# A four-part graph network on one core: ScalarE's order in the message stage, a copied-out gather in the attention nodes, wide fp32 one-hots for the degrees, four input buffers in the mixing

### Which function is being tuned?

```
deg = segment_sum(ones, dst)                      # also counts by src
# attention (L0): alpha = softmax over the edges of a source node
out = segment_sum((h[dst] + edge_attr @ W_edge) * alpha, src).mean(heads) + bias
x = x + out;  h = relu(layernorm(x))
for i in range(4):                                # PNA (L1)
    msg  = concat(h[src], h[dst]) @ WM + bM
    s, mx, mn = segment_sum / max / min (msg, dst)
    mean = s / deg;  var = relu(segment_sum(msg*msg, dst)/deg - mean*mean);  std = sqrt(var)
    agg  = concat(mean, mx, mn, std, var, s)
    hu   = concat(h, agg, agg*amp, agg*att) @ WU + bU
    out  = leaky_relu(batchnorm(hu) @ Wmix + bmix, 0.01) + h
    h    = relu(batchnorm(out)) + h
```

### What does the change do?

It has four parts. (1) In the message stage the squared mean goes to a buffer of its own, `msq`, and ScalarE's order becomes square, second half of the scaling (one turn later than before), deviate (one turn later), squared mean, first half of the scaling, keep_u. (2) In the attention nodes ScalarE, not VectorE, picks the 12 columns out of the gathered rows, and it also copies the other 128 columns to `raw`, after which the gather's buffer is free; VectorE reads `raw`. (3) In the degrees the one-hots are made from fp32 instead of fp16 operands, and those for the high part in one broadcast tensor_tensor for four tiles (128x1568) instead of four tensor_scalar (128x392); TensorE takes them in that order. (4) In the mixing `hT` has four buffers instead of two, and loads may run four steps ahead.

```
+FREE_SOME = {"mix_mixed": 4, ...}        # it was among those that start at 2
 # pipeline() and Turn take body=2 or 4 turns in the loop; h4 = at % 4; slot4 counts every fourth

 # degrees
+        low, high = sb("low", [P, 2, TILES]), sb("high", [P, 2, TILES])
-                        V.tensor_tensor(hot_low[:, b], iota_h[:, 0:P]...broadcast_to([P, 2, HOTB, P]),
-                                        low_h[:, :, ...].unsqueeze(3).broadcast_to([P, 2, HOTB, P]),
-                                        ALU.is_equal).then_inc(low_made, 1)
-                        for j in range(HOTB):
-                            for n in range(2):
-                                V.tensor_scalar(hot_high[:, b, n, j, :], iota_h[:], high[n][:, ...], None,
-                                                ALU.is_equal).then_inc(hot, 1)
+                        V.tensor_tensor(hot_low[:, b], iota[:, 0:P]...broadcast_to([P, 2, HOTB, P]),
+                                        low[:, :, tiles].unsqueeze(3).broadcast_to([P, 2, HOTB, P]), ALU.is_equal).then_inc(low_made, 1)
+                        for n in range(2):
+                            V.tensor_tensor(hot_high[:, b, n], iota[:].unsqueeze(1).broadcast_to([P, HOTB, TILES]),
+                                            high[:, n, tiles].unsqueeze(2).broadcast_to([P, HOTB, TILES]), ALU.is_equal).then_inc(hot, 1)
 # TensorE
-                        for j in range(HOTB):
-                            for n in range(2):
-                                pe.wait_ge(hot, i * (2 * HOTS) + (b * HOTS + 2 * j + n + 1))
+                        for n in range(2):
+                            pe.wait_ge(hot, i * 4 + (2 * b + n + 1))
+                            for j in range(HOTB):

 # attention_nodes, VectorE
-                def pick(t, link):
-                    dve.wait_ge(got_in[t.h], t.slot(16 * WB))
-                    V.tensor_copy(acc[:, t.h]..., got[:, t.h, :, 2 * D:S0W]).then_inc(sems("atn_picked"), 1)
                 def add_edge(t, link):
                     dve.wait_ge(sems("atn_edge_made"), t.n())
-                    link(V.tensor_tensor(heads[:], got[:, t.h, :, 0:2 * D]..., psW[:]..., ALU.add))
+                    dve.wait_ge(used, t.n() + 2)
+                    link(V.tensor_tensor(heads[:], raw[:, t.h]..., psW[:]..., ALU.add))
                     V.sem_inc(sems("atn_edge_used"), 1)
-                    V.sem_inc(used, 1)
-                node_pipeline(dve, ..., [(1, add_edge, 1), (0, pick, 0), (1, sum_heads, ...), (2, normed, ...)])
+                node_pipeline(dve, ..., [(1, add_edge, 1), (1, sum_heads, ...), (2, normed, ...)])
 # ScalarE
+                def pick(t, link):
+                    act.wait_ge(got_in[t.h], t.slot(16 * WB))
+                    act.wait_ge(x_used, t.n())
+                    nc.scalar.copy(acc[:, t.h]..., got[:, t.h, :, 2 * D:S0W]).then_inc(sems("atn_picked"), 1)
+                    act.wait_ge(sems("atn_edge_used"), t.n())
+                    act.wait_ge(sems("atn_picked"), t.n())
+                    nc.scalar.copy(raw[:, t.h], got[:, t.h, :, 0:2 * D]).then_inc(used, 1)
-                node_pipeline(act, None, [(0, copy_edge, 0), (1, store_xh, 0), ...])
+                node_pipeline(act, None, [(0, pick, 0), (0, copy_edge, 0), (1, store_xh, 0), ...])

 # pna_edges, ScalarE
                 def square_mean(t, link):
                     act.wait_ge(n_("mean0"), t.n())
-                    S.activation(zsq[:], mean0[:], ACT.Square).then_inc(n_("m2"), 1)
+                    S.activation(msq[:], mean0[:], ACT.Square).then_inc(n_("m2"), 1)
-                     [(lag, square, 0), (lag + 3, keep_u, 0), (lag, square_mean, 0), (lag + 1, lambda t, link: scale(t, link, 0), 0),
-                      (lag, deviate, 0), (lag + 1, lambda t, link: scale(t, link, 1), 0)])
+                     [(lag, square, 0), (lag + 2, lambda t, link: scale(t, link, 1), 0), (lag + 1, deviate, 0), (lag, square_mean, 0),
+                      (lag + 1, lambda t, link: scale(t, link, 0), 0), (lag + 3, keep_u, 0)])
 # VectorE
-                    link(V.tensor_tensor(agg[:, h, 4, :], agg[:, h, 4, :], zsq[:], ALU.subtract))
+                    link(V.tensor_tensor(agg[:, h, 4, :], agg[:, h, 4, :], msq[:], ALU.subtract))

 # pna_mix
-        hT, y, z = sb("hT", [P, 2, DC]), ...
+        hT, y, z = sb("hT", [P, 4, DC]), ...
-                    sp.dma_start(hT[:, t.h], ...).then_inc(hT_in[t.h], 16)
+                    sp.dma_start(hT[:, t.h4], ...).then_inc(hT_in[t.h4], 16)
-                    act.wait_ge(n_("mixed"), t.n())
+                    act.wait_ge(n_("mixed"), t.n() + 2)
```

More of the change, by code:

```diff
@@ L249 @@
             "pne_turned", "pne_scanned", "pne_slots_kept", "pne_agg", "pne_product_used", "pne_scaled", "pne_u_turned",
-            "mix_mixed", "mix_biased", "pno_made", "pno_multiplied",
+            "mix_biased", "pno_made", "pno_multiplied",
             "end_made", "end_turned", "end_summed", "hid_raw_used", "sum_turned", "sum_weighted", "sum_scanned", "sum_copied",
@@ L254 @@
             "cou_three_turned", "cou_three_copied", "cou_three_multiplied", "cou_three_used", "fin_got_used")
-FREE_SOME = {"ate_lane_used": 1, "ate_px_turned": 4, "ate_px": 8, "ate_scanned": 8, "ate_diff": 3,
+FREE_SOME = {"mix_mixed": 4, "ate_lane_used": 1, "ate_px_turned": 4, "ate_px": 8, "ate_scanned": 8, "ate_diff": 3,
              "pne_biased": 1, "pne_u_kept": 1, "pno_rows": 4}
@@ L301, with __init__, slot4, pipeline @@
 class Turn:
-    def __init__(self, rep, i, at, steps=STEPS):
-        self.rep, self.i, self.at, self.steps, self.h = rep, i, at, steps, at % 2
-        self.s = i * 2 + at
+    def __init__(self, rep, i, at, steps=STEPS, body=2):
+        self.rep, self.i, self.at, self.steps, self.body = rep, i, at, steps, body
+        self.h, self.h4, self.s = at % 2, at % 4, i * body + at
     def n(self, k=1):
-        return self.rep * (self.steps * k) + self.i * (2 * k) + (self.at + 1) * k
+        return self.rep * (self.steps * k) + self.i * (self.body * k) + (self.at + 1) * k
     def slot(self, k=16):
-        return self.rep * ((self.steps + 1 - self.h) // 2 * k) + self.i * k + (self.at // 2 + 1) * k
-def pipeline(eng, sem, parts, rep=0, steps=STEPS, peel=0):
+        return self.rep * ((self.steps + 1 - self.h) // 2 * k) + self.i * (self.body // 2 * k) + (self.at // 2 + 1) * k
+    def slot4(self, k=16):
+        return self.rep * (self.steps // 4 * k) + self.i * (self.body // 4 * k) + (self.at // 4 + 1) * k
+def pipeline(eng, sem, parts, rep=0, steps=STEPS, peel=0, body=2):
     total = steps * sum(k for _, _, k in parts)
     lag = max([peel] + [l for l, _, _ in parts])
-    turns = (steps - lag) // 2
-    per_turn = 2 * sum(k for _, _, k in parts)
+    turns = (steps - lag) // body
+    per_turn = body * sum(k for _, _, k in parts)
     link = Link(eng, sem, rep * total)
@@ L334, in time @@
                 before = link.n
-                turn = Turn(rep, i, t - l, steps)
+                turn = Turn(rep, i, t - l, steps, body)
                 turn.first = not inside and t - l < 2
@@ L344, in pipeline @@
         link.base, link.n = rep * total + done + i * per_turn, 0
-        time(lag, i, True)
-        time(lag + 1, i, True)
+        for t in range(body):
+            time(lag + t, i, True)
     link.base, link.n = rep * total, done + turns * per_turn
-    for t in range(lag + 2 * turns, steps + lag):
+    for t in range(lag + body * turns, steps + lag):
         time(t)
@@ L633, in degrees @@
         pb = lambda n, s: ctx.enter_context(nc.psum_tensor("deg_" + n, s, F32))
-        iota, iota_h = sb("iota", [P, TILES]), sb("iota_h", [P, TILES], mybir.dt.float16)
+        iota = sb("iota", [P, TILES])
         tri = sb("tri", [P, P])
@@ L640, in degrees @@
         part_i = sb("part_i", [P, TILES], I32)
-        high = [sb("high0", [P, TILES]), sb("high1", [P, TILES])]
         hot_low, hot_high = sb("hot_low", [P, 2, 2, HOTB, P], BF16), sb("hot_high", [P, 2, 2, HOTB, TILES], BF16)
-        low_h = sb("low_h", [P, 2, TILES], mybir.dt.float16)
+        low, high = sb("low", [P, 2, TILES]), sb("high", [P, 2, TILES])
         count = [pb("count0", [P, 512]), pb("count1", [P, 512])]
@@ L710, in _ @@
                 link(V.memset(ones[:], 1.0))
-                link(V.tensor_copy(iota_h[:], iota[:]))
                 link(V.tensor_copy(dst_f[:], dst_i[:]))
@@ L716, in _ @@
                     link(V.tensor_scalar(part_i[:], keys[:], P - 1, None, ALU.bitwise_and))
-                    link(V.tensor_copy(low_h[:, n, :], part_i[:]))
+                    link(V.tensor_copy(low[:, n, :], part_i[:]))
                     link(V.tensor_scalar(part_i[:], keys[:], 7, None, ALU.logical_shift_right))
-                    link(V.tensor_copy(high[n][:], part_i[:]))
+                    link(V.tensor_copy(high[:, n, :], part_i[:]))
                 link(V.memset(zero[:], 0.0))
@@ L724, in _ @@
                         dve.wait_ge(used, i * (2 * HOTS) + (b + 1) * HOTS)
```

(49 more changed lines are left out.)

### What does the profiler show before the change?

How to read it: one execution, slowest core, us unless ns; L and a number is a source line. 1 busy time by engine, 2 the same in 40 slices (tenths; PEclk the granted TensorE clock), 3 DMA queues, 4 the chain that set the end, 5 groups by cost and what they waited for, 6 DMA issues and landing times. The chain is left out here.

```text
span 10517.8 us, 136972 instructions
## 1 busy us (share of the span) xinstructions
PE 4965.7 (47%) x31837; PEld 3756.5 (36%) x31837; DVE 6008.6 (57%) x9564; ACT 2389.5 (23%) x7986; POOL 5863.6 (56%) x5492
## 2 busy tenths in 40 slices
PE   1556105875421377658865886488622244330000
PEld 0442003542210366446644664466512234220000
DVE  6449806867643577757775777577745556331111
ACT  0000003431110255425532554255400000000000
POOL 0769875546657655125522552255207767677777
PEclk9559555555555699879987998799855566555555
DMA  1650003448743444374437443744393345332222
GB/s 47 82 80 0 1 4 81 105 94 104 104 79 81 97 109 107 87 203 112 112 89 203 112 111 89 203 111 112 88 163 56 61 97 114 73 65 41 39 39 38
DMA packets 1516652, 944.78 MB, mean 90 GB/s; under 512 B 1136572, under 2 KB 1261336, under 8 KB 1515982
## 3 DMA queue, kind: packets, MB, share of 16 engines
q1 hardware_dynamic: 541266, 492.57, 16.8%
q0 software_dynamic: 175616, 187.21, 13.9%
q10 hardware_dynamic: 799680, 264.02, 10.7%
HBM read 673.69 MB, written 268.04 MB: 90 GB/s over the span
## 5 line engine op out<-in xcount | busy, mean ns | idle before, releaser
L133 POOL DMA_INDIRECT pne_z<-msg_table,pne_index x1176 | 1291.4, 1098 | 1885.4 <-DMA pne_index<-src_slots 1554.6
L1819 PE MATMUL pne_psH<-pne_w_agg,pne_agg 64*128 64x192 f32 x18816 | 1773.9, 346 | 467.5 <-DVEq L1954 467.5
L1819 PEld LDWEIGHTS pne_psH<-pne_w_agg,pne_agg 64*128 64x128 f32 x18816 | 1668.5, 202 | 681.4 <-DVEq L1954 514.8
L1858 ACT ACTIVATE pne_scaled<-pne_psH,slot_scal 128x64 f32<-128x64 f32 x4704 | 1001.5, 342 | 33.2 <-PE pne_psH L1819 33.0
L133 POOL DMA_INDIRECT deg_got<-att_src,deg_index x392 | 669.8, 1709 | 144.8 <-issue 122.7
L133 POOL DMA_INDIRECT hid_raw<-x,hid_index x392 | 401.3, 1024 | 553.6 <-DMA hid_index<-src_slots 427.4
L133 POOL DMA_INDIRECT pne_z<-msg_nodes,pne_index x392 | 430.5, 1098 | 343.9 <-DMA pne_index<-src_rows 233.2
L133 POOL DMA_INDIRECT att_got<-pay_rows,att_index x392 | 388.5, 991 | 377.5 <-DMA att_index<-edge_of 241.1
L133 POOL DMA_INDIRECT atn_got<-att_scan,atn_index x392 | 419.3, 1070 | 285.7 <-issue 122.2
L2649 DVE TENSOR_TENSOR fin_y<-fin_got,fin_dis_s 128x512 f32<-128x512 f32 x49 | 34.1, 696 | 908.5 <-DMA fin_x<-x,fin_slots 908.5
L133 POOL DMA_INDIRECT ate_got<-att_table,ate_index x392 | 378.7, 966 | 304.1 <-DMA ate_index<-ate_rows 192.7
(11 more groups left out here) (557 smaller groups left out, 12545.0 us busy)
## 6 DMA issues: line engine op xcount, KB each, us to landing
pne_line<-lines SPq DMA_DIRECT2D x784, 128.0 KB
pne_hT<-hT SPq DMA_DIRECT2D x392, 256.0 KB, 3.8
pne_mask<-mask_dst SPq DMA_DIRECT2D x392, 192.0 KB
mix_hT<-hT SPq DMA_DIRECT2D x112, 448.0 KB, 3.4
pno_hT<-hT SPq DMA_DIRECT2D x84, 448.0 KB, 4.9
hT<-pno_hn ACTq DMA_DIRECT2D x84, 448.0 KB, 5.8
msg_table<-pno_msg_rows ACTq DMA_DIRECT2D x168, 224.0 KB, 5.1
att_scan<-ate_out ACTq DMA_DIRECT2D x98, 280.0 KB, 3.5
```

The lines of the kernel that those rows point to most:

```text
L133: return pool.indirect_dma_start(out=out, out_offset=None, in_=table, in_offset=bass.IndirectOffsetOnAxis(ap=index, axis=0))
L1819: last = nc.tensor.matmul(psH[:, s, g, j, 0:W], agg[half, t.h, a, cols], w_agg[half, a, :], start=(a == 0), stop=(a == AGGS - 1))
L1858: last = S.activation(scaled[:, s, n, j, g, :], psH[:, s, g, j, c * D:(c + 1) * D], ACT.Copy, scale=scal[:, q, g, col])
```

### What were the times without the change?

| what | value |
|---|---|
| median of 3 runs | 10495.23 us (10395.62 to 10510.55) |
| the profiled execution | 10519.62 us, span 10517.8 us |
| PE busy | 4965.7 us, 47% |
| DVE busy | 6008.6 us, 57% |
| ACT busy | 2389.5 us, 23% |
| POOL busy | 5863.6 us, 56% |

### What was predicted before the run?

The prediction took TensorE's 12.7 us a step, 13.6 us with handovers, as the message stage's floor. Gains of 450, 90, 50 and 20 us took 10495 to 9885 us, called 9910 us for jitter, 8 times in 10 between 9730 and 10160 us.

### Did it help?

The edit saved 4.1% of the run time.

The kernel after takes 10053.12 us (median of 4; 10049.92 to 10057.44), the kernel before 10502.89 us beside it (10395.62 to 10515.51): a ratio of 0.959, 95% interval 0.9536 to 0.9645. On another chip the same two kernels took 9980.34 us and 10425.99 us, a ratio of 0.9585 (0.9538 to 0.9632). The prediction was 9910 us, with a range of 9730 to 10160 us. The time lies in the range, on its slow side: 450 us were gained where 585 were forecast.

What follows compares the result with a forecast made beforehand.

Steps and rivals of the forecast that it cites:

- The mis-sized term: Message stage: a step falls from about 15.9 us to 13.6 us, a gain of 2.3 us x 196 = 450 us.
- jitter: Message stage: two engines both nearly full, so 9910 us was forecast instead of the summed 9885 us.
- TensorE's 12.7 us and handovers: Message stage: TensorE's 80% of a 15.9 us step becomes the floor, 13.6 us with some handovers.
- Degrees: One-hot stage: with fp32 compares GpSimd's gathers go on beside VectorE's one-hots; gain about 90 us.
- its idle stretch at the end: Degrees: VectorE's idle time of some 250 us behind its part takes its work's growth of about 160 us.
- Attention nodes: GpSimd's 104.9 us wait for VectorE to free the gather's buffer goes; half counted, 50 us, as DMA is busy 0.8.
- Mixing: Mixing stage: deeper loads gain 20 us.
- The strongest way to slower: Message stage: late deviate delays the product, VectorE's combine waits; degrees: GpSimd stays shut out; 10750 us; slower by over 1%: 0.02.
- The two losses: Message step staying near 16.5 us, +120 us; GpSimd shut out during a longer one-hot loop in the degrees, +160 us.

### Why was the prediction right in its direction and 135 us too hopeful?

**The main cause is ScalarE's order in the message stage.** The prediction said that VectorE's scans wait for squares that stand behind the second half of the scaling on ScalarE, and that the new order frees them. That was right. The kernel after spends 356 us less between the first and last scans of the four stages (2980.8 to 2625.1 us), and with the old order put back alone they took 2977.4 us again and the kernel 10318 us, where two kernels that keep the second half of the scaling behind the next square took 9977 and 9980 us on the same chip. Of the order, the second half of the scaling (about 2.55 us) is what mattered: with it alone moved behind the next square, and deviate (ScalarE's part that turns the variance into the deviation) left ahead, a step took 13.58 to 13.80 us, the same within 0.06 us as with both moved (13.53 to 13.76 us). The extra buffer for the squared mean gains nothing by itself, as the old order with that buffer shows; read from the code, it is what allows the order with deviate a turn later, and that move gained nothing either.

**The mis-sized term is that stage's step.** The prediction put a step at 15.9 us before and 13.6 us after, 2.3 us x 196 = 450 us. The 15.9 us stand in no row; five scans in a row in the first and slowest of the four stages, from 4006.67 to 4070.18 us, lie 15.9 us apart. From first to last scan the four stages took 15.78, 15.42, 15.44 and 15.46 us a step before and 13.53, 13.68, 13.71 and 13.76 us after: 1.85 us x 192 = 356 us. The wait that the prediction took for it, 474.5 us or 2.4 us a step, also holds 62 us ahead of the first scans of the stages, which stayed; between the steps it was 412.6 us, 2.15 us a step, and VectorE's waits for its own results took back a part of that (259 us before, 315 us after). The longer emptying of the pipeline cost 16 us more, which comes with deviate a turn later (13 to 15 us less with deviate put back); the sum had no term for that. The prediction's sum was 610 us (25 us were taken off for jitter), the two profiles differ by 465 us, and this stage holds 94 + 16 = 110 us of those 145; degrees, attention nodes and mixing hold 18, 11 and 7.

**What bounds the step now was named wrongly, and its number was near by luck.** The prediction took TensorE's 12.7 us and handovers as the floor and came to 13.6 us, against 13.67 us on the mean. But TensorE was busy 12.2 us a step before (585.86 us in the 48 steps of the second stage, at a granted clock of 0.93) and only 11.4 us after (549.49 us, at 0.98), and it still waits in the kernel after (236.7 us for deviate, 85.0 us for VectorE, 69 us for keep_u, ScalarE's copy of `psU`). With deviate left in its own turn the first of these went, with keep_u moved forward the last went, and in both the time came back as a wait for VectorE with the step unchanged (2631.8 and 2622.2 us for the four stages). So TensorE's waits on ScalarE are slack. That VectorE sets the step is read from the trace: its busy time is 11.6 us a step in both kernels (555.82 and 556.15 us in the second stage), it is now 85% busy, and most of its idle time lies in pieces of 0.2 to 0.5 us ahead of several parts of each step, where it waits for its own last result. In the second stage these pieces are 78 us, 1.6 us a step; its waits for other engines behind the first scan are 19 us, 0.4 us a step. This timeline of the kernel after, at the turn from one step to the next, shows it (start us, length us, engine, line):

```profile
5599.54 0.47 DVE L1956 TENSOR_TENSOR pne_u<-pne_scaled 128x256 f32<-128x256 f32 x1 [0.50 <-DVE pne_agg L1937]
5600.05 0.42 DVE L1957 TENSOR_TENSOR pne_u<-pne_u,pne_scaled 128x256 f32<-128x256 f32 x1
5600.93 0.69 DVE L1949 BATCH_NORM_STATS2 stats<-U  x1 [0.45 <-DVE pne_u L1957]
5601.92 1.28 DVE L1908 TENSOR_TENSOR_SCAN pne_sums<-pne_mask,pne_sums,pne_psZ 128x512 f32<-128x512 bf16 x1 [0.30 <-DVE stats L1949]
```

No run took work from VectorE in this stage, so this last step is argued, not shown by an experiment.

**Degrees: 72 us where 90 were forecast, and by another limit.** The prediction said that narrow fp16 compares keep GpSimd out of its gathers, and that in fp32 the gathers would go on. The first half was right: with only the high part's compares made narrow and fp16 again, one gather stood for 173.55 us as one of 239.34 us had in the kernel before, and the last copy of the gathered table came at 1536.9 us instead of 1508 to 1510 us. The second half was too hopeful: beside the wide fp32 compares GpSimd makes 45 gathers in 100 us, against 80 beside an idle VectorE. The prediction expected VectorE's longer loop (292 to 442 us, +150 us; 160 were forecast) to use up part of its idle stretch at the end (276.67 us; 250 were forecast) and so to end the stage; with the measured sizes that would have been a gain of 127 us, so the 90 us came as near to the 72 us as they did by luck. But VectorE still waits for the gathers at the end, 53.10 us where it waited 276.67 us; these are the two waits ahead of the reciprocal that follows the last copy of the gathered table, kernel before and then after:

```profile
1583.25 2.60 DVE L878 RECIPROCAL deg_cum<-deg_tmp 128x392 f32<-128x392 f32 x1 [276.67 <-ACT deg_tmp L939]
```

```profile
1511.10 2.60 DVE L879 RECIPROCAL deg_cum<-deg_tmp 128x392 f32<-128x392 f32 x1 [53.10 <-ACT deg_tmp L940]
```

The wide compare is what costs here: with four narrow compares from fp32 in place of each wide one, 76 gathers went through in 100 us, the loop was 61 us shorter, the next stage began 120.7 us earlier, and the kernel took 9868 us in one execution where kernels with the wide compares took 9977 and 9980 us on that chip. So the change left some 110 us in this stage. The trace of the kernel after shows how the gathers lose their time: each of the 197 that start in the loop ends 0.81 to 0.83 us behind the end of a compare, as if it had to wait that compare out. Here the compare ends at 901.32 us and the gather at 902.14 us:

```profile
899.54 1.78 DVE L731 TENSOR_TENSOR deg_hot_high<-deg_iota,deg_high 128x1568 bf16<-128x1568 f32 x1
900.75 1.39 POOL L133 DMA_INDIRECT deg_got<-att_src,deg_index  x1 [0.30 <-issue]
```

Whether the width counts or that the wide form reads two tensors where the narrow one reads one isn't shown, as no run changed one of the two alone.

The Trainium skill, "GPSIMD Engine Reference", section "Key points", says that GpSimd shares its SBUF interfaces with VectorE and that contention comes from VectorE instructions in a 2-port performance mode or with two SBUF inputs. The wide compare has two SBUF inputs and halved the gathers, which agrees (45 against 80 in 100 us). The Trainium skill, "VectorE: DVE Perf Modes", section "What auto-detection actually checks", says that a single source and a destination in SBUF bring 2x_2P if their outermost dimensions are even or equal, as 392 and 392 are, and 4x_2P if all tensors are also 16-bit. By this both narrow compares would be in a 2-port mode; in the traces the fp32 one (0.36 us) left 76 gathers in 100 us and the fp16 one (0.25 us) stopped them, so for how much is lost the measurement decides.

**Attention nodes: 39 us where 50 were forecast.** The prediction counted half of GpSimd's wait of 104.9 us for the gather's buffer, because the DMA engines were 0.8 busy. The wait went, the wait for the index grew by 60 us, and the DMA share rose from 0.78 to 0.88 over the stage. On another chip the same part was worth 60 us: 629.1 us with VectorE picking the columns and reading the gathered rows and 569.4 us with ScalarE doing the copies. So the forecast of 50 us lies between the two, and the size isn't known better than that.

**Mixing: 13 us where 20 were forecast.** The four stages take 107.1 to 107.6 us each from first to last step where they took 110.2 us. Nothing else changed in this stage; no run took the buffers back.

The strongest way to slower that the prediction named, a product that comes so late that VectorE waits for it, didn't occur: VectorE's wait for the scaled product grew only from 51.1 to 76.3 us over 196 steps. GpSimd wasn't shut out either, with 45 gathers in 100 us. (The two losses that it named, 120 and 160 us, give 10775 us on top of 10495 us, not 10750 us.)

### What carries over to other kernels?

An engine that serves several others in a fixed order should do first what the engine that sets the step waits for; here 2.55 us of work moved behind a 0.69 us square gave most of the gain: 341 us between the kernel with that move alone and the one with the old order, of 493 us that the first gained over the kernel before on that chip. Moving other parts too made the steps no shorter. Take the step of a stage from the first and last start of one instruction over all steps, not from a few steps of a timeline: some 0.4 us a step was most of the error. Where GpSimd gathers beside VectorE, count gathers in a window for each form of VectorE's instruction: here the form with the fewest VectorE microseconds stopped them wholly, and the widest one nearly halved them.

### What did the runs show of the hardware that was not expected?

- The same VectorE result, a 128x392 bf16 one-hot, leaves GpSimd very different room. Narrow from fp16: 0.25 to 0.26 us of VectorE each, gathers one in 2.98 us and then none for 174 to 239 us. Narrow from fp32: 0.36 us each, 76 gathers in 100 us. Wide from fp32: 1.74 us for four, 45 gathers in 100 us, each ending 0.81 to 0.83 us behind a compare. Why the gathers first go on slowly and then stop wholly beside the fp16 form is open.
- TensorE's granted clock in the one-hot loop went from 1.00 (2.4 GHz) to 0.63 in the window from 850 to 950 us; over the whole loop it was 0.99 before and 0.56 after, near the lower level of 1.2 GHz. TensorE's pauses ahead of these matmuls grew from 99.9 to 171.0 us in all, in a loop of 442 us instead of 292 us, and the mean of the 784 matmuls went from 343 to 501 ns. It cost nothing, as VectorE is 100% busy there and sets the loop.
- One program's attention stage took 608 us on one chip and 569 us on another, at a DMA share of 0.88 and 0.86, while its message stages agreed within 1 us (2625.1 and 2624.6 us). Each is one profile, and why the attention stage differs isn't shown. So compare such a stage between kernels on one chip alone.
